# Mean and variance of row tiles 4 and 6 made by ScalarE in two accumulating passes, in the first stage of a fused attention and feed-forward kernel

## The chip, the cores and the metric

The kernel runs on all 8 cores of one Trainium2 chip. The metric is device time in microseconds (us) of the slowest core. The kernel before took 540.79 us, the median of 3 runs (539.93 to 551.51). Each core works alone: four batches of 2048 rows are split over four pairs of cores, and both cores of a pair compute the keys and values of all 2048 rows of their batch, but queries and outputs only for their own 1024.

## The reference

```python
x = x + _layernorm(_L0_attn_ref(_layernorm(x), wq_a, q_a_norm_w, wq_b, wkv_a, kv_a_norm_w, wkv_b, wo))
x = x + _layernorm(_L0_ffn_ref(_layernorm(x), W, b, lora_A, lora_B, gate_w, gate_b))
# _layernorm(x): (x - mean) / sqrt(var + 1e-5), over the last axis (2048), no weights
# attention, x is [4, 2048, 2048], 16 heads of 128 (64 plain, 64 rotary), latent ranks of 64:
q   = rms_norm(x @ wq_a) @ wq_b
ckv = x @ wkv_a                        # 64 latent columns and 64 rotary key columns
kv  = rms_norm(ckv[..., :64]) @ wkv_b
softmax(q k' * 128**-0.5) v, then @ wo
```

What the change touches is the innermost `_layernorm(x)`, ahead of the attention: mean and variance of each of the 2048 rows of a core, over 2048 float32 values. The feed-forward part is a dense layer with a two-of-eight low-rank update.

## The kernel before, in words

The program is written by hand with one instruction stream for each engine and semaphores between them. It has three stages. The change is in the first.

**Stage one: normalise, transpose, project.** The 2048 rows of a core are 16 row tiles (`RT_F`) of 128 rows by 2048 values. Tiles are loaded in float32 by SyncE (1024 KB each) into `NXT = 6` buffers `xtmp`; tile rt+6 is asked for when tile rt has been normalised. The load of tile rt has its own count, `d_x[rt % 6]`. For each tile:

- `ln_stats` on VectorE (DVE): four `bn_stats` of 128x512 (L1022) and one `bn_aggr` (L1029) give mean and variance in `mv[rt % 4]`, and add 1 to the semaphore `v_stat`;
- `inv_std` on ScalarE (ACT): a Ln (L843) and an Exp (L846) of 128x1 make 1/sqrt(var + eps) in `rstd`;
- the normalised tile `lnb` in bf16 is made by VectorE in one `tensor_scalar` (L1037), or, for the tiles of `ACT_NORM = (6, 7, 10, 11, 14)`, by ScalarE in one pass over 128x2048 (L866), after VectorE made a 128x1 bias (L1045);
- TensorE (PE) transposes it in 16 matmuls against the identity (L468) into two PSUM tiles `psP`, and ScalarE copies each half to `slab` (`slab_out`, L855).

After every four tiles (`GR = 4`, a group) TensorE projects the slab in 16 matmuls of `project_a` (psA, L482) and 16 of `project_b` (psB, L490). `project_a(g)` waits until the slab copies of its group are done. RMS statistics (`square`, `squares`, `inv_rms`), rotary keys (`rope_keys`, L1058 to L1061) and latents (`latents`) follow on the engines in turn.

**The order of the work** is written out, not planned. VectorE does in step rt: `ln_stats(rt + 2)`, then `norm(rt)` or nothing, then a bias for a tile of `ACT_NORM`, then group work. In step rt = 6 it also does `rope_keys(0)`, then waits for `d_wq` and scales the query weights `wqbaug_b` by the norm weight (L1116), and in step 7 it goes on with `ln_stats(9)` and `latents(0)`. ScalarE does in step rt: `inv_std(rt + 2)`, a `norm(rt + 1)` if the tile is its own, a `square`, `slab_out(rt)`, and group work. So `slab_out(7)` stands behind `inv_std(9)` in ScalarE's queue, and `inv_std(9)` waits for `ln_stats(9)`.

**Loads of weights** are issued by GpSimd (POOL), which also casts them to bf16. It paces them by `v_stat`: `wqkva` at 2, `wqnt`, `wknt`, `cosk`, `sink` at 4, and `wqbaug` (L427) at 6, followed in its queue by copies of the rotary tables within SBUF (L431), four memsets and `brow`:

```python
            pl.wait_ge(v_stat, 6)
            pl.dma_start(out=wq3[:, :, 128:384],
                         in_=wqbaug_d.rearrange("p (a c) -> p a c", c=256)).then_inc(d_wq, 16)
            pl.wait_ge(d_rope, 32)
...
                if rt == GR + 2:
                    ve.wait_ge(d_wq, 16)
```

**Stage two** is the attention: 512 units of scores (L587), exponentials on ScalarE (L933) and attention matmuls (L613), with query making and projections in between, ordered by a planner. **Stage three** is the second normalisation and the feed-forward part, bound by TensorE (L775, L622). The change touches neither.

Of the kernel before, what the change touches and what calls it, by code (L numbers as in the profile page):

```python
# [7 lines left out]
F32 = mybir.dt.float32  # L8
BF16 = mybir.dt.bfloat16
AF = mybir.ActivationFunctionType  # L10
# [3 lines left out]
D = 2048  # L14
# [44 lines left out]
NXT = 6  # L59
NST = 4  # L60
NLN = 4
ACT_NORM = (6, 7, 10, 11, 14)
X_USES = [("R", 0), ("M", 0), ("M", 1), ("R", 1), ("C", 0), ("R", 2), ("C", 1)]
X_AT = {use: k for k, use in enumerate(X_USES)}
N_X = len(X_USES)

# [69 lines left out]
def build_full():  # L136
# [24 lines left out]
    with contextlib.ExitStack() as ST:  # L161
        E = ST.enter_context

        def sem(name):
            return E(nc.semaphore(name))
# [59 lines left out]
        one = Stretch(nc, d0, SB_HI)  # L225
# [7 lines left out]
        mv = [one.take(f"mv{i}", [128, 2], F32) for i in range(NST)]  # L233
        rstd = [one.take(f"rstd{i}", [128, 1], F32) for i in range(NST)]
        nbias = [one.take(f"nbias{i}", [128, 1], F32) for i in range(NST)]
        xtmp = [one.take(f"xtmp{i}", [128, D], F32) for i in range(NXT)]
        lnb = [one.take(f"lnb{i}", [128, D]) for i in range(NLN)]
        slab = [one.take(f"slab{i}", [128, RT_F * 512]) for i in range(2)]

# [43 lines left out]
        d_wqk, d_wv, d_ident = sem("d_wqk"), sem("d_wv"), sem("d_ident")  # L283
        d_rows, d_wqkva = sem("d_rows"), sem("d_wqkva")
        d_x = [sem(f"d_x{i}") for i in range(NXT)]
        d_wo, d_agw, d_bcat = sem("d_wo"), sem("d_agw"), sem("d_bcat")
        d_wt = [sem(f"d_wt{t}") for t in range(RT_F)]
        d_xr = [sem(f"d_xr{i}") for i in range(NX)]
# [5 lines left out]
        v_wq, v_stat = sem("v_wq"), sem("v_stat")  # L294
# [25 lines left out]
        def ln_at(rt):  # L320
            if rt in ACT_NORM:
                return a_ln, ACT_NORM.index(rt) + 1
            return v_ln, rt + 1 - len([a for a in ACT_NORM if a < rt])

# [509 lines left out]

        @blk.scalar
        def _scalar(ac):
            def inv_std(rt):
                i2 = rt % NST
                ac.wait_ge(v_stat, rt + 1)

                if rt >= NST:
                    ac.wait_ge(*ln_at(rt - NST))
                ac.activation(rstd[i2][:, :], mv[i2][:, 1:2], AF.Ln,  # L843
                              bias=eps_b[:, 0:1]).then_inc(a_lnrs, 1)
                ac.wait_ge(a_lnrs, rt + 1)
                ac.activation(rstd[i2][:, :], rstd[i2][:, :], AF.Exp,  # L846
                              scale=-0.5).then_inc(a_rstd, 1)
# [13 lines left out]
            def norm(rt):  # L861
                i2 = rt % NST
                ac.wait_ge(v_nb, ACT_NORM.index(rt) + 1)

                ac.wait_ge(t_T, 2 * (rt - NLN + 1))
                ac.activation(lnb[rt % NLN][:, :], xtmp[rt % NXT][:, :], AF.Identity,  # L866
                              bias=nbias[i2][:, 0:1], scale=rstd[i2][:, 0:1]).then_inc(a_ln, 1)
# [39 lines left out]

            ac.wait_ge(p_eps, 2)
            inv_std(0)
            inv_std(1)  # L910
            for rt in range(RT_F):
                g = rt // GR - 1
                if rt + 2 < RT_F:
                    inv_std(rt + 2)

                if rt + 1 in ACT_NORM:
                    norm(rt + 1)
                if g >= 0 and rt % GR == 1:
                    square(g)
                slab_out(rt)  # L920
                if g >= 0 and rt % GR == 1:
                    inv_rms(g)
                if rt == GR + 3:
                    merge_out(0)
                    merge_out(1)
                if g >= 1 and rt % GR == 2:
                    latents_out(g - 1)
# [89 lines left out]
        def _vector(ve):  # L1017
            def ln_stats(rt):
                i2 = rt % NST
                ve.wait_ge(d_x[rt % NXT], 16 * (rt // NXT + 1))  # L1020
                for i in range(4):
                    n = vs.after(ve.bn_stats(st6[i2][:, i * 6:(i + 1) * 6],  # L1022
                                             xtmp[rt % NXT][:, i * 512:(i + 1) * 512]))
                ve.wait_ge(vs.sem, n)

                if rt >= NST:
                    ve.wait_ge(a_lnrs, rt - NST + 1)
                    ve.wait_ge(*ln_at(rt - NST))
                ve.bn_aggr(mv[i2][:, :], st6[i2][:, :]).then_inc(v_stat, 1)  # L1029

            def norm(rt):
                i2 = rt % NST
                ve.wait_ge(a_rstd, rt + 1)

                if rt >= NLN:
                    ve.wait_ge(t_T, 2 * (rt - NLN + 1))
                ve.tensor_scalar(lnb[rt % NLN][:, :], xtmp[rt % NXT][:, :], mv[i2][:, 0:1],  # L1037
                                 rstd[i2][:, 0:1], ALU.subtract, op1=ALU.mult).then_inc(v_ln, 1)
# [37 lines left out]
            def queries(k, ps_a, ps_b, ps_c, first=False):  # L1076
# [20 lines left out]
                rotary(odd, slice(64, 128))  # L1097

            ln_stats(0)
            ln_stats(1)  # L1100
            for rt in range(RT_F):
                g = rt // GR - 1
                if rt + 2 < RT_F:
                    ln_stats(rt + 2)
                if rt not in ACT_NORM:
                    norm(rt)
                if rt + 1 in ACT_NORM:
                    norm_bias(rt + 1)
                if 0 <= g < 2 and rt % GR == 2:
                    rope_keys(g)  # L1110
                if 0 <= g < 2 and rt % GR == 3:
                    latents(g)
                if rt == GR + 2:
                    ve.wait_ge(d_wq, 16)
                    ve.wait_ge(d_small, 48)
                    ve.tensor_scalar(wq3[:, :, 128:384], wq3[:, :, 128:384], qnw_b[:, 0:1], None,  # L1116
                                     ALU.mult).then_inc(v_wq, 1)
# [39 lines left out]
            def wo_piece(q, c, ps):  # L1157
                k = CHUNKS.index((q, c))
                ve.wait_ge(t_W, k + 1)
                ve.tensor_copy(y_s[q][:, c * 512:(c + 1) * 512], ps).then_inc(v_y0, 1)  # L1160
                ve.wait_ge(v_y0, k + 1)
                return vs.after(ve.bn_stats(st6b[q][:, c * 6:(c + 1) * 6],
                                            y_s[q][:, c * 512:(c + 1) * 512]))

            def wo_stats(q, ps, c):
                ve.wait_ge(t_W, 4 * q + c + 1)
                return vs.after(ve.bn_stats(st6b[q % 2][:, c * 6:(c + 1) * 6],
                                            ps[:, c * 512:(c + 1) * 512]))
# [32 lines left out]
            for i in range(2 * NH):  # L1201
# [13 lines left out]
                if i in CHUNK_AT:  # L1215
                    n = wo_piece(*CHUNK_AT[i], ps)
# [40 lines left out]
            def ff_stats(q, c):  # L1257
                ve.wait_ge(t_F, 4 * q + c + 1)
                return vs.after(ve.bn_stats(st6f[q % 2][:, c * 6:(c + 1) * 6],  # L1259
                                            psF[:, c * 512:(c + 1) * 512]))  # L1260
# [27 lines left out]
            for q in range(RT_O):  # L1288
                for c in range(4):
                    n = ff_stats(q, c)  # L1290
# [6 lines left out]
                if q + 2 < RT_O:  # L1297
                    for c in range(4):
                        n = wo_stats(q + 2, psW, c)
# [81 lines left out]
```

## Time and profile before

| | |
|---|---|
| median of 3 runs | 540.79 us |
| lowest, highest | 539.93, 551.51 us |
| the profiled execution's own time | 539.62 us |
| its span (core 2, the slowest) | 538.1 us |
| spans of the 8 cores | 533.8 to 538.1 us |
| granted TensorE clock of core 2 | 0.964 of full |
| share of the span that VectorE, ScalarE, TensorE are busy | 56%, 62%, 84% |

The span runs from the first to the last instruction of the core; the time of an execution holds a little around it (539.62 against 538.1 us). Rows of a timeline give the start, the busy time, the engine and the line of `kernel.py`, and in brackets how long the engine had been idle before and what ended that idle time.

### The profile page before, as it was taken

To read this page: it belongs to the slowest core of one execution; us is meant where nothing else is said; L and a number is where in the kernel's file an instruction comes from. 1 tells how busy PE (TensorE), PEld (TensorE's weight loads), DVE (VectorE), ACT (ScalarE), POOL (GpSimd) and SP (SyncE) were. 2 spreads that over 40 slices of the span, in tenths; PEclk is the share of its full clock that TensorE was granted. 3 is DMA by queue.
4 is the path that set the end of the run, shared out by engine and by line. 5 is a ranking of instruction groups with operands and counts; after the bars stand their busy time and mean duration, and the time that the engine had idled before them with its cause. 6 is when DMAs were issued, how large, how long until landed. Compare 5 with 4: busy or idle time off the path is not lost.

```text
span 538.1 us, 10150 instructions; the slowest of 8 cores (533.8 to 538.1 us)
## 1 busy us (share of the span) xinstructions
PE 450.1 (84%) x3925; PEld 246.9 (46%) x3995; DVE 303.2 (56%) x560; ACT 332.2 (62%) x349; POOL 26.4 (5%) x46
## 2 busy tenths in 40 slices
PE   0228577898898998999999999999999999999692
PEld 0224344345555555555555555644444444444341
DVE  3668786535333443445554565457686866768613
ACT  1335779479999999999999999603131230313112
POOL 3231000044000000000000000000000000000000
PEclk9999697899999999999999999899999999999987
DMA  8999540039999993003000017292432423121212
GB/s 228 264 261 317 202 157 2 0 22 154 176 183 175 160 180 48 12 11 90 12 11 11 12 12 166 51 231 103 117 139 58 160 56 99 79 40 78 41 79 78
DMA packets 36832, 57.49 MB, mean 107 GB/s; under 512 B 27888, under 2 KB 28400, under 8 KB 32688
## 3 DMA queue, kind: packets, MB, share of 16 engines
q1 hardware_dynamic: 30832, 40.64, 26.9%
q0 software_dynamic: 5952, 16.19, 18.5%
q8 instruction: 32, 0.52, 0.4%
q14 instruction: 16, 0.13, 0.1%
HBM read 57.82 MB, written 8.39 MB: 123 GB/s over the span
## 4 chain that ended last, share of the span: by engine, by line
PE 44%; ACT 42%; DMA 5%; DVE 4%; issue 3%; SPq 1%; DVEq 0%; ACTq 0%
ACT eS L933 38%; PE psF L775 21%; PE psW L622 8%; DMA xtmp<-x_full 5%; PE psA L482 4%; PE psB L490 3%; PE psS L587 2%; PE psP L468 2%; PE psW L766 1%; ACT slab L855 1%; DVE st L1022 1%; PE psF L786 1%; PE psO L613 1%; PE psO L622 1%; SPq L335 1%
## 5 line engine op out<-in xcount | busy, mean ns | idle before, releaser
L933 ACT ACTIVATE eS<-psS 128x1536 bf16<-128x1536 f32 x171 | 230.3, 1628 | 9.8 <-PE psS L587 8.0
L587 PE MATMUL psS<-QX,cT 128*128 128x512 bf16 x485 | 134.7, 383 | 16.3 <-ACT eS L933 13.3
L775 PE MATMUL psF<-Wt,lnT 128*128 128x512 bf16 x501 | 115.9, 385 | 5.8 <-ACT psF L986 5.4
L613 PEld LDWEIGHTS psO<-cK,eS 128*128 128x128 bf16 x2048 | 88.0, 98 | 47.8 <-issue 12.0
L613 PE MATMUL psO<-cK,eS 128*128 128x65 bf16 x2048 | 95.9, 194 | 1.3 <-ACT eS L933 0.3
L775 PEld LDWEIGHTS psF<-Wt,lnT 128*128 128x128 bf16 x512 | 50.4, 99 | 66.5 <-issue 10.0
L587 PEld LDWEIGHTS psS<-QX,cT 128*128 128x128 bf16 x512 | 38.4, 98 | 53.3 <-ACT eS L933 27.1
L468 PE MATMUL psP<-ident_b,lnb 128*128 128x128 bf16 x256 | 23.2, 258 | 41.6 <-DVE lnb L1037 32.7
L1022 DVE BATCH_NORM_STATS2 st<-xtmp 128x6 f32<-128x512 f32 x64 | 39.5, 678 | 16.7 <-DMA xtmp<-x_full 16.7
L622 PE MATMUL psW<-wo_b,woL 128*128 128x512 bf16 x188 | 41.9, 379 | 4.1 <-ACT a_sb L970 4.0
L1259 DVE BATCH_NORM_STATS2 st6f<-psF 128x6 f32<-128x512 f32 x32 | 21.4, 693 | 41.2 <-PE psF L790 27.6
L855 ACT ACTIVATE slab<-psP 128x1024 bf16<-128x1024 f32 x32 | 30.9, 1017 | 18.0 <-PE psP L468 17.8
L468 PEld LDWEIGHTS psP<-ident_b,lnb 128*128 128x128 bf16 x256 | 19.9, 117 | 47.2 <-issue 45.5
L970 ACT ACTIVATE a_sb<-psW 128x136 f32<-128x136 f32 x8 | 2.3, 283 | 59.4 <-PE psW L766 59.4
L1125 DVE RECIPROCAL rec<-psO 128x4 f32<-128x4 f32 x32 | 5.8, 183 | 55.8 <-PE psO L613 55.5
L622 PEld LDWEIGHTS psW<-wo_b,woL 128*128 128x128 bf16 x192 | 18.4, 98 | 25.7 <-issue 4.4
L1074 DVE TENSOR_TENSOR QX<-u_s,t_s 64x512 bf16<-64x512 f32 x32 | 22.0, 687 | 2.5 <-DVE t_s L1092 0.5
L482 PE MATMUL psA<-slab,wqkva_b 128*128 128x512 bf16 x60 | 20.1, 505 | 3.9 <-ACT slab L855 3.6
L1160 DVE COPY y_s<-psO 128x512 f32<-128x512 f32 x8 | 5.5, 692 | 28.1 <-PE psO L622 28.1
L1177 DVE BATCH_NORM_STATS2 st6c<-xr 128x6 f32<-128x512 f32 x32 | 19.8, 680 | 0.6
L986 ACT ACTIVATE psF<-bias_s 128x1536 f32<-128x1536 f32 x7 | 10.2, 1455 | 15.5 <-DVE xr L1276 15.5
L1276 DVE SCALAR_TENSOR_TENSOR xr<-psF,rstdf,xr 128x2048 f32<-128x2048 f32 (+1 forms) x11 | 19.2, 1762 | 0.0
(119 smaller groups left out, 394.2 us busy)
## 6 DMA issues: line engine op xcount, KB each, us to landing
xtmp<-x_full SPq DMA_DIRECT2D x16, 1024.0 KB, 12.8
Wt<-wt POOLq DMA_DIRECT2D x16, 512.0 KB, 53.5
xr<-x_full SPq DMA_DIRECT2D x8, 1024.0 KB, 6.7
out<-xr SPq DMA_DIRECT2D x7, 1024.0 KB, 3.9
wo_b<-wo POOLq DMA_DIRECT2D x1, 4096.0 KB, 31.5
wqkva_b<-wqkva POOLq DMA_DIRECT2D x1, 1024.0 KB, 14.7
out<-xr SPq DMA_DIRECT2D x4, 256.0 KB, 3.4
bias_s<-brow SPq DMA_DIRECT2D x1, 768.0 KB, 4.4
```

The costliest lines, as they stand in the source:

```text
L468: mm = te.matmul(psP[half][:, t * 128:(t + 1) * 128], lnb[rt % NLN][:, tt * 128:(tt + 1) * 128], ident_b[:, :], start=True, stop=True)
L482: mm = te.matmul(psA[:, :], wqkva_b[:, t * 256:t * 256 + 128], slab[g % 2][:, t * 512:(t + 1) * 512], start=(t == 0), stop=(t == RT_F - 1) ...
L587: mm = te.matmul(psS[buf(e)][:, j * 512:(j + 1) * 512], cT[:, kt * 128:(kt + 1) * 128], QX[i % NQX][:, :], start=True, stop=True)
L613: mm = te.matmul(psO[0][:, t * 65:(t + 1) * 65], eS[e % NE][:, j * 512 + t * 128:j * 512 + (t + 1) * 128], cK[:, kt * 65:(kt + 1) * 65], s ...
L622: mm = te.matmul(ps[:, cols], woL[p][:, q * 128:(q + 1) * 128], wo_b[:, p * D + c * 512:p * D + (c + 1) * 512], start=(p == 0), stop=(p == ...
L775: te.matmul(psF[:, c * 512:(c + 1) * 512], lnT2[q % 2][:, t * 128:(t + 1) * 128], Wt_sb[t][:, c * 512:(c + 1) * 512], start=(t == 0 and (q ...
L855: ac.activation(slab[rt // GR % 2][:, :].rearrange("p (t r) -> p t r", r=512)[:, half * 8:(half + 1) * 8, rt % GR * 128:(rt % GR + 1) * 12 ...
L933: ac.activation(eS[e % NE][:, 0:n], psS[buf(e)][:, 0:n], AF.Exp, scale=SCALE).then_inc(a_exp, 1)._wait_ge(t_S, e + 1)
L1022: n = vs.after(ve.bn_stats(st6[i2][:, i * 6:(i + 1) * 6], xtmp[rt % NXT][:, i * 512:(i + 1) * 512]))
L1074: ve.tensor_tensor(dst[64:128, :], u_s[rows, :], t_s[rows, :], ALU.add).then_inc(v_qx, 1)
L1177: n = vs.after(ve.bn_stats(st6c[q % 2][:, c * 6:(c + 1) * 6], xr[q % NX][:, c * 512:(c + 1) * 512]))
L1259: return vs.after(ve.bn_stats(st6f[q % 2][:, c * 6:(c + 1) * 6], psF[:, c * 512:(c + 1) * 512]))
```

## The change

ScalarE makes mean and variance of the two tiles of `ACT_STAT = (4, 6)`; VectorE's `ln_stats` returns at once for them. For each, ScalarE makes one pass over 128x2048 with Identity and an accumulator output (the sum), a 128x1 operation for the negative mean and one for the mean, a second pass with Square and that bias and an accumulator output (the sum of squared deviations), and a 128x1 operation for the variance, then the Ln and Exp as before. The passes write a scratch tile `pass_b`. ScalarE's waits on `v_stat` for other tiles are counted down by the tiles left out. GpSimd's waits on `v_stat` (2, 4 and 6) are not in the diff.

```diff
+ACT_STAT = (4, 6)
...
+        sums = one.take("sums", [128, 3], F32)
+        pass_b = one.take("pass_b", [128, D])
...
+        a_mean, a_var = sem("a_mean"), sem("a_var")
...
         @blk.scalar
         def _scalar(ac):
+            def stats(rt):
+                n, i2 = 3 * ACT_STAT.index(rt), rt % NST
+                ac.wait_ge(d_x[rt % NXT], 16 * (rt // NXT + 1))
+                ac.wait_ge(*ln_at(rt - NST))
+                ac.activation(pass_b[:, :], xtmp[rt % NXT][:, :], AF.Identity,
+                              accum_out=sums[:, 0:1]).then_inc(a_mean, 1)
+                ac.wait_ge(a_mean, n + 1)
+                ac.activation(sums[:, 1:2], sums[:, 0:1], AF.Identity,
+                              scale=-1.0 / D).then_inc(a_mean, 1)
+                ac.wait_ge(a_mean, n + 2)
+                ac.activation(mv[i2][:, 0:1], sums[:, 0:1], AF.Identity, scale=1.0 / D)
+                ac.activation(pass_b[:, :], xtmp[rt % NXT][:, :], AF.Square,
+                              bias=sums[:, 1:2], accum_out=sums[:, 2:3]).then_inc(a_mean, 1)
+                ac.wait_ge(a_mean, n + 3)
+                ac.activation(mv[i2][:, 1:2], sums[:, 2:3], AF.Identity,
+                              scale=1.0 / D).then_inc(a_var, 1)
+
             def inv_std(rt):
                 i2 = rt % NST
-                ac.wait_ge(v_stat, rt + 1)
+                if rt in ACT_STAT:
+                    stats(rt)
+                    ac.wait_ge(a_var, ACT_STAT.index(rt) + 1)
+                else:
+                    ac.wait_ge(v_stat, rt + 1 - len([a for a in ACT_STAT if a < rt]))
...
             def ln_stats(rt):
                 i2 = rt % NST
+                if rt in ACT_STAT:
+                    return
                 ve.wait_ge(d_x[rt % NXT], 16 * (rt // NXT + 1))
```

## Rows read from the trace of the kernel before

**Rows 1.** The page: busy time of VectorE over the span.

```profile
PE 450.1 (84%) x3925; PEld 246.9 (46%) x3995; DVE 303.2 (56%) x560; ACT 332.2 (62%) x349; POOL 26.4 (5%) x46
```

**Rows 2.** The chain that ended last: start us, us, engine, tile and line.

```profile
63.77 5.71 PE psA L482 x15
...
87.44 4.15 PE psA L482 x15
```

**Rows 3.** Timeline of VectorE in stage one, in order of time.

```profile
26.54 2.47 DVE L1022 BATCH_NORM_STATS2 st<-xtmp 128x6 f32<-128x512 f32 x4 [2.61 <-DMA xtmp<-x_full]
...
32.41 2.47 DVE L1022 BATCH_NORM_STATS2 st<-xtmp 128x6 f32<-128x512 f32 x4 [1.70 <-DMA xtmp<-x_full]
35.13 0.26 DVE L1029 BATCH_NORM_AGGREGATE mv<-st 128x2 f32<-128x24 f32 x1 [0.24 <-DVE st L1022]
...
39.07 2.47 DVE L1022 BATCH_NORM_STATS2 st<-xtmp 128x6 f32<-128x512 f32 x4 [2.07 <-DMA xtmp<-x_full]
...
43.22 2.46 DVE L1022 BATCH_NORM_STATS2 st<-xtmp 128x6 f32<-128x512 f32 x4
...
51.93 0.68 DVE L1061 TENSOR_TENSOR cT<-u_s,t_s 64x512 bf16<-64x512 f32 x1
56.84 0.74 DVE L1116 TENSOR_SCALAR wqbaug_b<-wqbaug_b,qnw_b 64x2048 bf16<-64x2048 bf16 x1 [4.23 <-DMA wqbaug_b<-wqbaug]
57.51 2.46 DVE L1022 BATCH_NORM_STATS2 st<-xtmp 128x6 f32<-128x512 f32 x4
60.21 0.26 DVE L1029 BATCH_NORM_AGGREGATE mv<-st 128x2 f32<-128x24 f32 x1 [0.24 <-DVE st L1022]
...
74.01 0.69 DVE L1058 TENSOR_TENSOR u_s<-psA,cosk_b 64x512 f32<-64x512 f32 x1 [0.76 <-PE psB L490]
```

**Rows 4.** Timeline of ScalarE in stage one, in order of time.

```profile
25.30 1.94 ACT L855 ACTIVATE slab<-psP 128x1024 bf16<-128x1024 f32 x2 [1.64 <-PE psP L468]
...
32.08 1.94 ACT L855 ACTIVATE slab<-psP 128x1024 bf16<-128x1024 f32 x2 [1.82 <-PE psP L468]
...
38.37 1.94 ACT L855 ACTIVATE slab<-psP 128x1024 bf16<-128x1024 f32 x2 [2.24 <-PE psP L468]
42.20 0.29 ACT L843 ACTIVATE rstd<-mv,eps_b 128x1 f32<-128x1 f32 x1 [1.89 <-DVE mv L1029]
...
46.62 1.94 ACT L855 ACTIVATE slab<-psP 128x1024 bf16<-128x1024 f32 x2 [3.83 <-PE psP L468]
...
48.97 2.09 ACT L866 ACTIVATE lnb<-xtmp,nbias,rstd 128x2048 bf16<-128x2048 f32 x1
...
60.62 0.29 ACT L843 ACTIVATE rstd<-mv,eps_b 128x1 f32<-128x1 f32 x1 [0.88 <-DVE mv L1029]
...
61.12 1.92 ACT L855 ACTIVATE slab<-psP 128x1024 bf16<-128x1024 f32 x2
```

**Rows 5.** Timeline of GpSimd: the issue of the query weights.

```profile
35.94 1.34 POOL L427 DMA_DIRECT2D wqbaug_b<-wqbaug  x1 [10.35 <-DVE mv L1029]
```

**Rows 6.** SyncE's queue: the issue of x tile 7, and its time to landing.

```profile
24.00 0.33 SPq L335 DMA_DIRECT2D xtmp<-x_full  x1
...
xtmp<-x_full SPq DMA_DIRECT2D x1, 1024.0 KB, 18.5
```

**Rows 7.** DMA issues of GpSimd: count, KB, us from issue to landing; last, core 1.

```profile
wqbaug_b<-wqbaug POOLq DMA_DIRECT2D x1, 256.0 KB, 20.7
cosk_b<-cosk POOLq DMA_DIRECT2D x1, 256.0 KB, 9.5
...
DMA to landing us min/median/max: 19.0/19.0/19.0
```

**Rows 8.** DMA queues, 42 to 58 us: packets, MB, share of the 16 engines.

```profile
q1 hardware_dynamic: 633, 4.62, 84.5%
q0 software_dynamic: 634, 0.51, 18.6%
```

**Rows 9.** Timeline of TensorE: the transposes of tile 7.

```profile
58.97 1.92 PE L468 MATMUL psP<-ident_b,lnb 128*128 128x128 bf16 x16 [4.11 <-ACT slab L855]
```

## The prediction

> **What bounds the kernel now.** I read the page first: VectorE is busy 56% of the span and ScalarE 62% [rows 1], averages over three stages, so they say nothing yet about stage one. The chain of waits comes next. It passes through stage one by way of the projections, and `project_a(1)`, the second group's, starts at 63.77 [rows 2]. Whatever moves that start moves the end, unless a later wait takes the movement up. The reader should therefore ask of each step what it does to 63.77.
>
> Then the timeline of VectorE. Up to 43 us it waits for x: the statistics of tiles 4, 5 and 6 began at 26.54, 32.41 and 39.07, each when its tile had landed, after 2.61, 1.70 and 2.07 us of idling [rows 3]. In this stretch VectorE has time to spare. From 57.51 on it hasn't: between 57.51 and 74.01 the only idle time that ends in work of another engine is 0.76 us, for psB [rows 3].
>
> Between the two stands one wait that the diff does not mention. After `rope_keys(0)`, whose last instruction ends at 51.93 + 0.68 = 52.6, VectorE idles 4.23 us until the query weights have landed, and scales them at 56.84 [rows 3]. The statistics of tile 9 follow at 57.51 and are aggregated by 60.21 + 0.26 = 60.47. ScalarE takes them at 60.62 and starts `slab_out(7)` at 61.12 [rows 4]. The transposes of tile 7 began at 58.97 and took 1.92 us for 16 [rows 9], so the first half was there at about 60.0: the weights, and not the transposes, release this slab copy, by 61.12 - 60.0 = 1.1 us. The copy ends at 61.12 + 1.92 = 63.04, and `project_a(1)` starts 0.73 us later. So the landing of the query weights (56.84) and the start of `project_a(1)` (63.77) are tied: 6.93 us apart, with no slack in between.
>
> **The change part by part.**
>
> *Removed from VectorE:* two times 2.47 for the four `bn_stats`, 0.24 of waiting and 0.26 for the aggregate, some 5.9 us [rows 3]. It lies where VectorE waits for loads anyway. Without tile 4, VectorE normalises tile 2 earlier, then waits for tile 5, whose landing (32.41) is set by the DMA queue. The end of group 0 follows from tile 5 and stays. Without tile 6 it normalises tile 4 right after tile 3, then waits for tile 7. That tile was asked for at 24.00 and landed 18.5 us later, at 42.5 [rows 6], where its statistics began at 43.22 [rows 3]. The gain is 43.22 - 42.6 = 0.6 us, and it ends at `rope_keys(0)`, which waits for psB, and then at the weights. I take 0 for all of it. If the cover (the loads) were gone, the whole 5.9 us would count.
>
> *Added to ScalarE:* per tile two passes over 128x2048 and three operations of 128x1, each dependent one behind a semaphore. The nearest row for a pass is the norm of 128x2048, 2.09 us; for a small one the Ln, 0.29 [rows 4]. Three small ones, with 0.1 each for the four hand-offs (the gap from Ln to Exp, an estimate from the 0.50 us between 60.62 and 61.12), give 2 x 2.09 + 3 x 0.29 + 0.4 = 5.45 us. No row shows what the accumulator output adds; between nothing and one more small operation per pass, that is 5.45 to 6.0. I take 5.7. A gain is excluded, as nothing is taken off ScalarE.
>
> Tile 4: ScalarE is free at 25.30 + 1.94 = 27.24 and the tile has landed by 26.5. Passes to 32.9, Ln and Exp to 33.4, and `slab_out(2)` starts there and not at 32.08: 1.4 us late, done at 35.4. Who waits: the transposes of tile 3, but these need tile 3 normalised, and `slab_out(3)` starts at 38.37 after 2.24 us of idling [rows 4]. It is covered. Tile 6: ScalarE is free at 38.37 + 1.94 = 40.3, the tile has landed at 39.07. Passes to 46.0, Ln and Exp to 46.5, and `slab_out(4)` starts at 46.62, released by TensorE, before which ScalarE idled 3.83 us [rows 4]. It just fits; at 6.0 us a pair it is 0.2 late. Behind it ScalarE is busy without a break up to `slab_out(6)`, so that lateness would reach the transposes of tile 7, where it has 1.1 us before it counts. 0 now, bounds 0 and +0.5. That cover grows if the weights come late.
>
> *Moved, though the diff does not show it:* GpSimd issues the query weights when `v_stat` reaches 6. The count is now short of tiles 4 and 6: tiles 0 to 3 make 4, tile 5 the fifth, and tile 7 the sixth. (The wait at 4, for tile 3, stays.) Before, the sixth was tile 5's, aggregated at 35.13 + 0.26 = 35.39, and the issue followed at 35.94 [rows 3, 5]. Now it is tile 7's: from 42.6, 2.97 us, so 45.6, and with the same 0.55 us the issue is at 46.1. That is 10.2 us later. The copies of the rotary tables, the memsets and `brow` go with it. Their readers come after the last group's transposes, so behind `project_a(2)` at 87.44 [rows 2]; issued by 49 and taking even 20.7 us, they are there by 70. If that cover were gone they would cost what the weights cost, as they are issued just behind them. The weights are not covered, as VectorE already waits for them.
>
> When do they land? This transfer took 20.7 us here and 19.0 on core 1 [rows 7], for 256 KB, because it shares the 16 DMA engines with x: from 42 to 58 us x had 84.5% of their time and this queue 18.6%, in 634 packets against 633 [rows 8]. The packets go in turns, and a small one waits for a large one of x. Moved by 10 us it meets x again: tiles 10, 11, 12 and 13 are still asked for (tile 13 when ScalarE has normalised tile 7, near 58), and x moves some 4.62 MB in 16 us, 3.5 us a tile, so the queue of x is not empty before 63 or 64. From below, the same 256 KB of `cosk` landed in 9.5 us [rows 7]: 46.1 + 9.5 = 55.6, in time. From above, 46.1 + 20.7 = 66.8. I take the row of the same transfer, at its quickest core because the tail meets an emptying queue: 46.1 + 19.0 = 65.1. It landed at 35.94 + 20.7 = 56.6 before. The landing moves by 8.5 us.
>
> From there on nothing takes it up. VectorE scales, makes statistics of tile 9, ScalarE waits, `slab_out(7)`, `project_a(1)`: all the terms are as before, and `project_a(1)` starts at 72.3. Behind it VectorE's backlog of tiles 9 to 15 starts 8.5 us late too, and the one gap there is 0.76 us, for psB, which is as late itself. TensorE waits longer ahead of `project_a(1)`; the two groups in the chain took 5.71 and 4.15 us [rows 2], so a colder clock is worth 0 to +1.6. I take 0: TensorE had already idled 4.11 us ahead of tile 7's transposes [rows 9], and the 5.71 behind them is the slowest kind in this chain.
>
> **Sum:** 0 (VectorE) + 0 (ScalarE) + 8.5 (weights) + 0 (clock) = +8.5 us. The profiled execution goes from a span of 538.1 to 546.6 and from 539.62 to 548.1; the median of the runs stands 1.2 above that execution, so 540.8 + 8.5 = **549.3 us**. The forecast's own range, with landings from 61.5 to 66.8 and the small bounds: 545.5 to 551.5.
>
> **The rivals.**
>
> *B, the weights still come in time (not slower).* Place: the same wait. For it: `cosk`, as large, took 9.5 us with x queued. Against it: this transfer itself took 19.0 and 20.7 on the two cores read. If it lands before 52.6, even the 4.23 us of now are gone, and 1.1 us is gained until the transposes of tile 7 bind; with ScalarE's bound that is 540.8 - 1.1 = 539.7 us, up to 540.8 if it lands by 56.6. It decides at a latency under 10.5 us. The Trainium skill's page "DMA: Bandwidth & Descriptors", section "Anatomy of one DMA — SWDGE (gpsimd) path", puts a transfer at 2.0 us plus its bytes over 436 GB/s; for 256 KB that would be an estimate of 2.6 us, a landing at 48.7, and so this rival. The trace has 20.7 for that same transfer, with x in the queues, and I go by it. Chance 0.13.
>
> *C, over 2% slower.* Place: the same wait, then TensorE. The weights take the full 20.7 us or a little more, because x is asked for sooner and its queue is never shorter, and `project_a(1)` runs cold: 10.2 + 1.6 = 11.8, so 552.6 us. It decides from a landing at about 66 with a cold clock, or 67.5 without. Against it: x holds the DMA engines to itself from 42 to 51 and gets ahead, so the tail should be lighter. Chance 0.13.
>
> *D, the freed VectorE time counts.* If stage one were bound by VectorE before 43 us too, 5.9 us are gained: 534.9 us. Against it: three waits for x in a row. Chance 0.04.
>
> **How the numbers follow.** The forecast has 0.70, B 0.13, C 0.13, D 0.04. The range 543 to 552.5 us leaves out B and D and part of C, some 2 in 10. A change of over 2% is one of over 10.8 us, to below 530 or above 551.6; about what a measurement of this kernel can tell from no change. Faster needs twice what D gives: 0.02. Slower is C and the forecast's top end: 0.16. Within 2%: 0.82.
>
> **What would show it.** In the profile after: GpSimd's L427 at 46 (not 36) and released by tile 7; VectorE idle ahead of L1116 for 12 us and not 4.23; L1116 at 65; `project_a(1)` at 72, and from there every part as long as before. ScalarE: two passes of about 2.1 us each at 27 and 40, `slab_out(4)` at 46.6 to 46.8. I am wrong if L1116 starts by 58 (B), if its wait is over 14 us (C), if `slab_out(4)` is over 1 us late (the passes cost more), or if `project_a(2)` has made up some of what `project_a(1)` lost.

## The result and the profile after

The changed kernel took 542.22 us, the median of 9 runs, against 539.94 for the kernel before in 9 runs, the three named above among them. The ratio is 1.0047, with a 95% interval of 1.0028 to 1.0067: it is slower by 0.5%, some 2.5 us. By the 2% bound that is no change, and the sign is beyond the noise. These two medians use all runs; the ratio, and every time and ratio further down, leaves out runs in which cores of a die were throttled. The profiled execution took 542.94 us with a span of 541.4 on core 2, which was the slowest before too (538.1), so the two can be laid side by side.

The forecast was 549.3 us, in a range from 543.0 to 552.5. The sign came as forecast, and the weights are where the time goes; but 8.5 us were forecast and 2.5 measured, so the time lies outside the range.

VectorE in the changed kernel, core 2, stage one (start us, busy us, engine, line, and in brackets idle time and what ended it):

```profile
31.81 2.47 DVE L1050 BATCH_NORM_STATS2 st<-xtmp 128x6 f32<-128x512 f32 x4 [7.84 <-DMA xtmp<-x_full]
34.52 0.27 DVE L1057 BATCH_NORM_AGGREGATE mv<-st 128x2 f32<-128x24 f32 x1 [0.24 <-DVE st L1050]
34.70 2.54 DVE L1065 TENSOR_SCALAR lnb<-xtmp,mv,rstd 128x2048 bf16<-128x2048 f32 x2
41.44 2.47 DVE L1050 BATCH_NORM_STATS2 st<-xtmp 128x6 f32<-128x512 f32 x4 [4.20 <-DMA xtmp<-x_full]
...
50.18 0.69 DVE L1089 TENSOR_TENSOR cT<-u_s,t_s 64x512 bf16<-64x512 f32 x1
60.08 0.74 DVE L1144 TENSOR_SCALAR wqbaug_b<-wqbaug_b,qnw_b 64x2048 bf16<-64x2048 bf16 x1 [9.22 <-DMA wqbaug_b<-wqbaug]
60.75 2.46 DVE L1050 BATCH_NORM_STATS2 st<-xtmp 128x6 f32<-128x512 f32 x4
```

The freed time is there to see, as idling: 7.84 us ahead of tile 5's statistics and 4.20 ahead of tile 7's, where three waits of 1.70 to 2.61 us stood [rows 3]. The wait for the query weights grew from 4.23 to 9.22 us, and the scaling starts at 60.08 instead of 56.84, 3.24 us later.

GpSimd's issue of these weights, and below it the time to landing:

```profile
44.97 0.98 POOL L432 DMA_DIRECT2D wqbaug_b<-wqbaug  x1 [19.86 <-DVE mv L1057]
...
DMA to landing us min/median/max: 14.9/14.9/14.9
```

The issue moved from 35.94 [rows 5] to 44.97, released now by the statistics of tile 7 (aggregated at 44.15). But the transfer took 14.9 us and not 20.7 [rows 7], which gave back 5.8 of the 9.0 us.

ScalarE, and the start of `project_a(1)` on TensorE:

```profile
37.34 1.94 ACT L881 ACTIVATE slab<-psP 128x1024 bf16<-128x1024 f32 x2 [1.81 <-PE psP L473]
39.17 1.91 ACT L846 ACTIVATE pass_b<-xtmp 128x2048 bf16<-128x2048 f32 x1
40.97 0.20 ACT L846 ACTIVATION_READ_ACCUMULATOR pass_b<-xtmp 128x1 f32 x1
...
41.67 1.99 ACT L853 ACTIVATE pass_b<-xtmp,sums 128x2048 bf16<-128x2048 f32 x1
43.56 0.19 ACT L853 ACTIVATION_READ_ACCUMULATOR pass_b<-xtmp,sums 128x1 f32 x1
...
44.19 0.30 ACT L869 ACTIVATE rstd<-mv,eps_b 128x1 f32<-128x1 f32 x1
44.58 0.20 ACT L872 ACTIVATE rstd<-rstd 128x1 f32<-128x1 f32 x1
44.86 1.94 ACT L881 ACTIVATE slab<-psP 128x1024 bf16<-128x1024 f32 x2
...
64.36 1.92 ACT L881 ACTIVATE slab<-psP 128x1024 bf16<-128x1024 f32 x2
```

```profile
67.01 4.56 PE L487 MATMUL psA<-slab,wqkva_b 128*128 128x512 bf16 x15 [6.87 <-ACT slab L881]
```

The statistics of a tile cost ScalarE 44.19 - 39.17 = 5.02 us, and end just ahead of `slab_out(4)`, which on this core shows no idle time any more where 3.83 us stood [rows 4]; on the others it shows 0 to 1.42 us. From the scaling on, all is as before: 60.08 to 67.01 is 6.93 us, the same 6.93 as from 56.84 to 63.77 [rows 2, 3]. `project_a(1)` is 3.24 us later and the span 3.3 us longer. On all eight cores of the changed kernel `project_a(1)` follows the scaling by 6.55 or 6.93 us, so the weights release it everywhere; in the kernel before that distance was 6.55 to 7.69 us.

The same over the 8 cores of the profiled executions, read from the same kinds of rows (means, us; a start is that of the first row of a group):

| | before | after |
|---|---|---|
| start of tile 5's statistics | 32.84 | 32.76 |
| from there to `project_a(0)` | 8.14 | 7.70 |
| `project_a(0)` to `project_a(1)` | 22.54 | 25.81 |
| `project_a(1)` to `project_a(2)` | 23.15 | 23.18 |
| first exponential at | 106.71 | 109.23 |

So there are two differences and not one: +3.27 us through the weights, and a small one of the other sign, -0.44 us, ahead of `project_a(0)`, which no step of the prediction has.

### The profile page after: what moved, and what is told of

It is laid out like the page before. It is cut to its first block, busy times and chain, and to the rows that moved or that the text cites. A ratio compares the mean times of both kernels' runs of the same rounds, so it can differ in the third digit from the quotient of the medians.

```text
span 541.4 us, 10156 instructions; the slowest of 8 cores (534.8 to 541.4 us)
## 1 busy us (share of the span) xinstructions
PE 447.8 (83%) x3925; PEld 245.4 (45%) x3995; DVE 297.7 (55%) x550; ACT 340.9 (63%) x363; POOL 26.0 (5%) x46
## 4 chain that ended last, share of the span: by engine, by line
ACT 41%; PE 39%; DMA 9%; DVE 6%; issue 3%; DVEq 0%; SPq 0%; ACTq 0%; POOLq 0%
ACT eS L959 39%; PE psF L780 21%; PE psW L627 8%; DMA xtmp<-x_full 6%; DVE st L1050 3%; DMA wqbaug_b<-wqbaug 3%; PE psA L487 2%; PE psS L592 2%; PE psW L771 1%; PE psB L495 1%; PE psF L791 1%; ACT slab L881 1%; PE psO L618 1%; PE psO L627 1%; PE psP L473 1%
## 5 line engine op out<-in xcount | busy, mean ns | idle before, releaser
L1050 DVE BATCH_NORM_STATS2 st<-xtmp 128x6 f32<-128x512 f32 x56 | 34.5, 678 | 21.1 <-DMA xtmp<-x_full 21.1
L996 ACT ACTIVATE a_sb<-psW 128x136 f32<-128x136 f32 x8 | 2.3, 284 | 58.7 <-PE psW L771 58.7
L1153 DVE RECIPROCAL rec<-psO 128x4 f32<-128x4 f32 x32 | 5.8, 183 | 55.4 <-PE psO L618 55.2
L487 PE MATMUL psA<-slab,wqkva_b 128*128 128x512 bf16 x60 | 17.9, 460 | 8.8 <-ACT slab L881 8.6
L1012 ACT ACTIVATE psF<-bias_s 128x1536 f32<-128x1536 f32 x7 | 10.2, 1455 | 15.5 <-DVE xr L1304 15.5
L963 ACT ACTIVATE rstdc<-mvc,eps_b 128x1 f32<-128x1 f32 x8 | 2.5, 308 | 26.8 <-DVE mvc L1211 26.8
```

Source lines behind the costliest of these rows:

```text
L487: mm = te.matmul(psA[:, :], wqkva_b[:, t * 256:t * 256 + 128], slab[g % 2][:, t * 512:(t + 1) * 512], start=(t == 0), stop=(t == RT_F - 1) ...
L1050: n = vs.after(ve.bn_stats(st6[i2][:, i * 6:(i + 1) * 6], xtmp[rt % NXT][:, i * 512:(i + 1) * 512]))
```

## The experiments

Labels in brackets name the kernels. Each ratio is against the kernel before, run beside it on the same chip; (e1) to (e4), (e5) to (e8) and (e9) to (e11) were measured in three groups, on three chips.

**The weights' lateness alone, and the change without it.** Four kernels, in each of which one line differs, GpSimd's wait ahead of the query weights. Theory W says that the late weights are the whole loss, theory P that ScalarE's passes cost time of their own:

```diff
-            pl.wait_ge(v_stat, 6)
+            pl.wait_ge(v_stat, 5)    # (e1) on the changed kernel
+            pl.wait_ge(v_stat, 8)    # (e2) on the kernel before; 7 in (e3), 9 in (e4)
```

Expected of (e1): 

> The changed kernel with GpSimd's wait before the query weights set to v_stat 5 instead of 6, so that tile 5's statistics release the issue again (near 35 us, as before the change). Theory W (the late weights are the whole loss): the landing is back near 56 us with a latency of 19 to 21 us, VectorE's wait ahead of the scaling is 4 to 6 us (VectorE arrives earlier by about 1 us), project_a(1) starts at 63 to 64 us, and the time is that of the kernel before within 0.2%, against 1.0047 for the change. Theory P (ScalarE's passes cost time of their own): the ratio stays at 1.003 or more although the weights land as before, and slab_out(4) is late.

Expected of (e2): 

> The kernel before with that wait set to v_stat 8, so that tile 7's statistics release the issue (46.2 us instead of 35.4) while VectorE still makes all statistics. Theory W: all of the loss of the change is here without any of its passes: landing latency 13 to 15 us as in the changed kernel, landing near 61 us, project_a(1) 3.5 to 5 us later than 63.8, ratio 1.006 to 1.009, a little more than the change since the issue is 1 us later. Theory P: ratio 1.000 to 1.002. Rival on the latency, L (it is short in the changed kernel because of the changed order of x loads, not because of the time of the issue): the latency stays at 19 to 21 us, landing at 67 us, ratio near 1.018.

Expected of (e3): 

> The kernel before with that wait set to v_stat 7, released by tile 6 (near 42 us). If latency falls with the time of the issue (x gets ahead while this queue is idle), 16 to 18 us, landing at 58.5 to 60 us, project_a(1) near 65.5 to 67 us. If the latency is fixed at 20 us for this kernel: landing at 62.5 us, project_a(1) at 69.5 us.

Expected of (e4): 

> The kernel before with that wait set to v_stat 9, released by tile 8 (near 50 us). With a latency that falls with the time of the issue, 10 to 12.5 us, landing at 61.5 to 63.5 us, project_a(1) near 68.5 to 70.5 us, the time 5 to 6.5 us up. With a fixed latency: landing at 71 us, the time 14 us up.

Measured (issue, latency and scaling as the range over the 8 cores, us; the rest as the mean over them; (e2) and (e4) ran 4 times and twice, the others 8 times or more):

| kernel | issue | latency | scaling starts | `project_a(0)` to (1) | ratio, 95% interval |
|---|---|---|---|---|---|
| before | 35.0 to 37.9 | 19.0 to 20.7 | 54.2 to 57.8 | 22.54 | 1 |
| changed | 45.0 to 47.4 | 11.2 to 14.9 | 56.8 to 61.1 | 25.81 | 1.0047 (1.0028 to 1.0067) |
| (e1) changed, at 5 | 35.2 to 38.6 | 19.2 to 21.0 | 55.5 to 58.5 | 22.68 | 0.9980 (0.9968 to 0.9992) |
| (e3) before, at 7 | 42.6 to 45.1 | 10.1 to 14.9 | 54.5 to 58.7 | 23.33 | 1.0011 (0.9995 to 1.0028) |
| (e2) before, at 8 | 47.2 to 50.1 | 9.7 to 13.5 | 57.4 to 63.7 | 26.19 | 1.0086 (1.0072 to 1.0100) |
| (e4) before, at 9 | 51.1 to 53.7 | 5.7 to 10.2 | 57.1 to 62.5 | 25.27 | 1.0092 (1.0069 to 1.0115) |

With the issue back (e1), the loss is gone, although ScalarE still makes its passes; with the issue late and no pass (e2), the loss is there, and it is larger, as the issue is later still. That settles it for theory W and against P: what lost time is one semaphore count that the statistics had been feeding. In (e1) the time is even a little under that of the kernel before, which W does not explain.

(e3) and (e4) missed what I expected of them on the side of too long a latency. In (e3) the transfer is issued 7.3 us later than in the kernel before (means over the cores), and the scaling starts at the same time, 56.5 us in the mean of both, where I expected landings of 58.5 to 60 us. In (e4) the latency was 5.7 to 10.2 us and not 10 to 12.5, and `project_a(1)` started at 64.1 to 69.1 us and not at 68.5 to 70.5; the time, 5.0 us up, fell at the edge of what I expected. Rival L, that the changed order of x loads shortened the transfer, falls with (e2) and (e3), where that order is the old one and the latency short too.

The 0.8 us that (e3) loses between the projections does not come through the scaling, which starts as before. The memsets behind the weights in GpSimd's queue moved too, and one of them, of 128x2048, met a normalisation on VectorE. Core 2 of (e3):

```profile
47.08 2.77 DVE L1037 TENSOR_SCALAR lnb<-xtmp,mv,rstd 128x2048 bf16<-128x2048 f32 x1
...
46.96 1.81 POOL L439 MEMSET brow_b<- 128x2048 bf16 x1
```

This pass takes 1.34 us elsewhere; it took 2.76 or 2.77 on all eight cores of (e3). In the kernels here 24 such passes start while this memset runs and have over 0.2 us of it left, and each ends 1.08 us after the memset does; `bn_stats` beside it keep their 2.47 us. In the kernel before, five cores have such a pass (1.37 to 2.02 us); in the changed one the memset falls on statistics, and none has. No run here takes the memset away, so that the 1.4 us of this pass are the 0.8 is likely and not shown.

**What the transfer waits for.** The DMA queues in windows of 2 us, q1 the x loads and q0 GpSimd's (packets, MB, share of 16 engines). Kernel before, core 2, 42 to 44 us, then 44 to 46:

```profile
q1 hardware_dynamic: 85, 0.64, 91.7%
q0 software_dynamic: 79, 0.04, 15.6%
...
q1 hardware_dynamic: 84, 0.60, 85.2%
q0 software_dynamic: 86, 0.04, 18.4%
```

Changed kernel, core 2, 52 to 54 us:

```profile
q1 hardware_dynamic: 59, 0.38, 62.7%
q0 software_dynamic: 240, 0.19, 54.5%
```

(e3), core 0, 52 to 54 us:

```profile
q0 software_dynamic: 333, 0.33, 76.7%
q1 hardware_dynamic: 36, 0.22, 45.6%
```

While x is queued deep, the two take turns: 79 packets against 85, 86 against 84. One of x carries about 7.5 KB and one of the weights 0.5, so the weights crawl. The weights are 512 packets. While they passed, from the first to the last of them, 500 to 586 packets of x went by on each core of the kernel before, which is one for one, and 217 to 378 on those of the changed kernel. While q0 is idle, x gets ahead: tiles 9 and 10 landed at 48.9 and 51.5 us on core 2, and at 51.0 and 55.2 before (tile 10 was also asked for 6 us sooner). A tile is asked for only when another has been normalised, so from 51.5 us on only one or two loads of x were under way there, where it had been two to four during the transfer in the kernel before. In the windows from 52 to 54, 209 of the 240 packets and 217 of the 333 are the weights'; the rest belongs to what stands behind them in the queue. In the Trainium skill, the page "DMA: Bandwidth & Descriptors", section "Queues, rings and completion order", says that a DMA engine goes round robin between the queue rows *that have work*, packet by packet; by that rule the first pair of windows is the case of two full queues and the others that of one running dry, and the trace agrees with both.

Turn-taking is not all of it. Kernel before, core 2, 36 to 41 us, right behind the issue at 35.94, has x and no packet of q0:

```profile
q1 hardware_dynamic: 223, 1.63, 102.2%
```

The first packet of the weights passed 4.6 to 5.4 us after the issue on the cores of the kernel before and 2.1 to 3.1 us after it on those of the changed one. So of the mean latency, 19.9 us before and 13.2 after, 2.5 us went ahead of the first packet and 4.3 behind it. What holds up the first packet is not shown; it comes sooner where less of x is under way.

(e8) measures the transfer alone. It stands on (e6), below, in which the scaling stands behind the last tile's step:

```diff
-            pl.wait_ge(v_stat, 6)
+            pl.wait_ge(v_stat, 14)
```

> The kernel before with the scaling late and GpSimd's wait for the query weights at v_stat 14 (tile 13, near 80 us), when no x is in flight. It measures the transfer alone. If the latency of 11 to 21 us is the company of the x loads, it falls to 3 to 5 us; if it is the transfer's own (64 rows, 512 pieces), it stays above 10 us. The time: as the second kernel of this call, since the weights are there by 90 us and are first wanted at 99 us.

Core 2 of (e8), the issue at 78.56 us, with the time to landing last:

```profile
wqbaug_b<-wqbaug POOLq DMA_DIRECT2D x1, 256.0 KB, 4.4
```

It took 4.3 to 5.3 us over the cores, the first packet 1.4 to 2.1 us after the issue, and the ratio is 0.9991 (0.9964 to 1.0019). So of the 20.7 us, 16 were company. By the fit that the Trainium skill's page "DMA: Bandwidth & Descriptors" has in its section "Anatomy of one DMA — SWDGE (gpsimd) path", an estimate would be 2.6 us; the trace has 4.4 without any x in flight.

**The wait taken out of the way.** VectorE's wait and scaling go behind the last tile, on the changed kernel (e5) and on the kernel before (e6):

```diff
-                if rt == GR + 2:
-                    ve.wait_ge(d_wq, 16)
-                    ...
+            ve.wait_ge(d_wq, 16)             # behind the loop over rt
+            ve.wait_ge(d_small, 48)
+            ve.tensor_scalar(wq3[:, :, 128:384], ...).then_inc(v_wq, 1)
...
                 if half == 0:
-                    ac.wait_ge(v_wq, 1)
+                    ac.wait_ge(d_small, 48)
```

Expected of (e5): 

> The changed kernel with the scaling of the query weights, and VectorE's wait for them, moved from step 6 to behind the last tile's step (VectorE idles there 8.5 us), and ScalarE's wait on it in the merge replaced by one on the small loads. GpSimd still issues at v_stat 6, near 46 us. Theory W: the late weights then cost nothing: project_a(1) starts 1 to 1.5 us earlier than in the kernel before, at about 62.5 us, as the transposes of tile 7 release slab_out(7); ratio 0.996 to 0.998. If something else in the change costs time, the ratio stays above that of the next kernel by 0.003 or more.

Expected of (e6): 

> The kernel before with the same move. Expected by theory W: the same as the kernel above, 0.996 to 0.998, since in neither does VectorE bind before 50 us. By rival D (VectorE's freed 5.9 us count once the weights are out of the way) this one is 0.003 to 0.01 slower than the one above.

Measured: (e5) ratio 0.9942 (0.9903 to 0.9980); (e6) ratio 0.9993 (0.9966 to 1.0021). (e6) missed: I expected 2 to 4 thousandths off and there is nothing to be seen. `project_a(0)` to `project_a(1)` went from 22.54 to 22.37 us only. The 1.1 us that the weights held up `slab_out(7)` were those of core 2, and of cores 0 and 4 like it: there TensorE idles 1.53 to 1.89 us ahead of `project_a(1)` in the kernel before, on the other five only 0.51 to 0.70, and in (e6) 0.51 to 0.94 on all. (e5) gained more than W allows. The difference between the two, 0.005, lies in what rival D had asked for, 0.003 to 0.01, though their intervals touch; run again as (e10), (e5) has 0.9963 (0.9951 to 0.9976).

**ScalarE's room.** (e7) is (e5) with one more pass over tile 6, its result unused:

```diff
+                if rt == 6:
+                    ac.activation(pass_b[:, :], xtmp[rt % NXT][:, :], AF.Identity).then_inc(a_more, 1)
+                    ac.wait_ge(a_more, 1)
```

> The first kernel of this call with one more pass over tile 6 on ScalarE (1.9 us, result unused). ScalarE's room before slab_out(4) is 0.3 to 0.8 us after the change, and it is busy without a break from there to slab_out(6). Theory: slab_out(4) starts 1.3 to 1.8 us later, the transposes of tile 7 and project_a(1) as well, and the time is 1.0 to 1.8 us (0.002 to 0.0035) above the first kernel's. If ScalarE is not what sets project_a(1) there: no difference.

ScalarE in (e7), core 3: the last small operations of the statistics and the slab copy behind them, with no idle time between:

```profile
47.25 0.29 ACT L872 ACTIVATE rstd<-mv,eps_b 128x1 f32<-128x1 f32 x1
47.64 0.20 ACT L875 ACTIVATE rstd<-rstd 128x1 f32<-128x1 f32 x1
47.75 1.92 ACT L884 ACTIVATE slab<-psP 128x1024 bf16<-128x1024 f32 x2
```

In (e5), core 3, the same copy still idled 1.04 us, released by TensorE:

```profile
46.45 1.02 ACT L881 ACTIVATE slab<-psP 128x1024 bf16<-128x1024 f32 x1 [1.04 <-PE psP L473]
```

The time is 538.97 us against 537.39 of (e5), 1.6 more, and within the 1.0 to 1.8 expected; the ratios, 0.9985 (0.9961 to 1.0008) and 0.9942, have intervals that overlap, so the trace has to bear it: `project_a(0)` to `project_a(1)` is 23.11 us against 21.93 in (e5) and 22.27 in (e10), and the copy's idle time is gone on all eight cores, where (e5) had 0 to 1.58 us. The change itself costs nothing here, but it leaves ScalarE less room than one more pass of 1.9 us needs.

**Where the small gain comes from.** (e1) against the kernel before, and (e5) against (e6), each show a gain that belongs to the statistics' move. Rival D says: VectorE's freed time. Theory G says: VectorE stops at fixed places of its program, and with fewer instructions these come to lie elsewhere. It came from rows of VectorE. In stage one of the kernel before, it stops at two places on all eight cores (core 2 here):

```profile
35.66 1.35 DVE L1037 TENSOR_SCALAR lnb<-xtmp,mv,rstd 128x2048 bf16<-128x2048 f32 x1 [0.27 <-issue]
...
83.57 0.26 DVE L1029 BATCH_NORM_AGGREGATE mv<-st 128x2 f32<-128x24 f32 x1 [0.62 <-DVE st L1022]
```

"issue" is idle time that nothing in the profile ends, and 0.62 stands where every other such row has 0.24 [rows 3]. Neither is there in the changed kernel. (e6) has three instructions fewer ahead of the second place, and its stop is three instructions further on (core 2):

```profile
82.40 1.35 DVE L1037 TENSOR_SCALAR lnb<-xtmp,mv,rstd 128x2048 bf16<-128x2048 f32 x1 [0.28 <-PE psP L468]
```

So it seems to go with the count of instructions, waits among them. Counted in VectorE's program, with the first stop ahead of the wait before its row, the two places are 128 instructions apart, and the trace goes on so: at multiples of 128 further on, VectorE stops again. Kernel before, core 2, 256 and 384 instructions behind the second place; every other row of these two lines has at most 0.10 us of idling there that its own engine ends:

```profile
243.55 0.69 DVE L1162 BATCH_NORM_STATS2 st6b<-y_s 128x6 f32<-128x512 f32 x1 [0.46 <-DVE y_s L1160]
...
309.55 1.41 DVE L1074 TENSOR_TENSOR QX<-u_s,t_s 64x512 bf16<-64x512 f32 x2 [0.46 <-DVE t_s L1092]
```

The test puts the count back and leaves the work out, on (e5) as (e9) and on (e1) as (e11):

```diff
                 if rt in ACT_STAT:
+                    for _ in range(9):
+                        ve.wait_ge(d_x[0], 16)
                     return
```

`ln_stats` of a tile is 9 instructions: a wait, four `bn_stats`, three waits, a `bn_aggr`.

Expected of (e9): 

> The changed kernel with the scaling late, and in place of each tile's statistics left out of VectorE's program (9 instructions per tile: three waits, four bn_stats, a wait and a bn_aggr, less what they are, so 9) stand 9 waits on a semaphore that is long satisfied. Theory G (in the kernel before, VectorE stops for 0.3 to 0.4 us at two fixed places of its program, which belong to the count of instructions and not to the data; the shorter program moves them to places that cost nothing): the stop is back ahead of the normalisation of tile 3, the stretch from the start of tile 5's statistics to project_a(0) is 8.1 us again instead of 7.7, project_a(1) to project_a(2) 23.2 instead of 22.6, and the time is 0.7 to 1.2 us above the kernel without the waits. Rival D (VectorE's freed busy time is what gains): no difference to the kernel without the waits, 7.7 and 22.6 us.

Expected of (e10), which is (e5) once more: 

> The changed kernel with the scaling late, once more beside the one above, for their difference: ratio 0.994 to 0.997 against the kernel before, and by theory G 0.0013 to 0.0022 below the kernel with the waits, by rival D equal.

Expected of (e11): 

> The changed kernel with the query weights issued at v_stat 5, and the same 18 waits. By theory G the gain of the kernel without them (ratio 0.998) goes: 0.9995 to 1.001. By rival D it stays at 0.998.

VectorE in (e11), core 7, both places:

```profile
38.37 0.26 DVE L1059 BATCH_NORM_AGGREGATE mv<-st 128x2 f32<-128x24 f32 x1 [0.24 <-DVE st L1052]
38.89 2.64 DVE L1067 TENSOR_SCALAR lnb<-xtmp,mv,rstd 128x2048 bf16<-128x2048 f32 x2 [0.26 <-issue]
...
87.09 0.26 DVE L1059 BATCH_NORM_AGGREGATE mv<-st 128x2 f32<-128x24 f32 x1 [0.61 <-DVE st L1052]
```

and in (e10), core 0, without the waits, the first of them, and the stop 18 instructions behind that of (e6), ahead of the normalisation of the last tile:

```profile
37.67 0.26 DVE L1057 BATCH_NORM_AGGREGATE mv<-st 128x2 f32<-128x24 f32 x1 [0.24 <-DVE st L1050]
37.85 2.53 DVE L1065 TENSOR_SCALAR lnb<-xtmp,mv,rstd 128x2048 bf16<-128x2048 f32 x2
...
89.63 1.35 DVE L1065 TENSOR_SCALAR lnb<-xtmp,mv,rstd 128x2048 bf16<-128x2048 f32 x1 [0.29 <-issue]
```

| kernel | tile 5's statistics to `project_a(0)` | `project_a(1)` to (2) | ratio, 95% interval |
|---|---|---|---|
| before | 8.14 | 23.15 | 1 |
| (e1) | 7.70 | 23.14 | 0.9980 (0.9968 to 0.9992) |
| (e11) = (e1) with 18 waits | 8.11 | 23.12 | 1.0006 (0.9998 to 1.0015) |
| (e6) | 8.13 | 23.19 | 0.9993 (0.9966 to 1.0021) |
| (e10) = (e5) again | 7.70 | 22.59 | 0.9963 (0.9951 to 0.9976) |
| (e9) = (e5) with 18 waits | 8.13 | 23.07 | 0.9982 (0.9972 to 0.9992) |

With the 18 waits both stops are back. In (e11) they have the old 0.27 and 0.62 us to a hundredth, on all eight cores; in (e9) the second stands where (e6) has it, with 0.28 us. The gain goes: wholly in (e11), and in (e9) by 0.0019 or 1.0 us, where 0.0018 stay. (e9) and (e10) ran side by side, and their two columns differ by 0.43 + 0.48 = 0.91 us, nearly all of that 1.0. It is not the waits' own time: nine of them stand between two normalisations that take 2.60 to 2.64 us together with them and 2.53 without. VectorE does no statistics of tiles 4 and 6 in (e1), (e5), (e9), (e10) or (e11), so the larger part of the gain is not its freed time.

Three things stay open. (e9) and (e6) have their stops in the same places and differ in where the statistics are made; (e9) is ahead by 0.0011, with intervals that overlap, and in no stretch clearly: `project_a(0)` to (1) is 22.0 us in it and 22.4 in (e6), but (e5) and (e10), the same kernel, differ by as much (21.9 and 22.3). The second stop cost nothing with the scaling in its old place: (e1) lacks it too, and its stretch from `project_a(1)` to (2) is not shorter than in (e11). And between (e1) and (e11), measured on two chips, the ratios differ by 0.0026 or 1.4 us, of which the first column has 0.41.

## Why the prediction missed

- **The bound: right.** The weights released the chain on core 2, and 6.93 us from scaling to `project_a(1)` stood before and after. That there was no slack was right for cores 0, 2 and 4; the others had some, as (e6) shows.
- **VectorE's 5.9 us worth nothing: right in kind, short by a term.** They became idling ahead of x, as said. That leaving instructions out moves a stop of VectorE off a place that counted was in no step; it gave 0.44 us ahead of `project_a(0)`.
- **ScalarE's passes worth nothing: right.** 5.02 us for a tile against 5.7 taken, below the lower bound of 5.45, since the pass without a bias takes 1.91 us and a small operation 0.20 and not 0.29. `slab_out(4)` was not late; (e7) shows that the cover ends within one more pass.
- **The issue 10.2 us later: right,** 9.03 measured, released by tile 7 as worked out. x was 1.2 us earlier in this execution. That the memsets go with it was said; that a memset can double the time of a VectorE pass beside it (e3) was in no step, and it is luck that in the changed kernel it met none.
- **The latency of 19.0 us kept: the step that failed.** It measured 14.9 on core 2 and 11.2 to 14.9 on all, and the landing moved by 3.2 us and not 8.5. The prediction took a latency from a row as if it belonged to the transfer, which alone takes 4.4 us (e8). The rest is x's: a wait ahead of the first packet, 5.4 us on core 2 before and 3.0 after, and then turns with x, which last while x has packets queued on the same engines, 15.3 us before and 11.9 after. I had argued that x's queue would not be empty before 63 us, which held, and missed that it would be thinner by then, as x had run ahead by what this queue had left it. The sentence against rival C said just that, "the tail should be lighter", and was given 1.7 us where it was worth 5.8. The 633 packets against 634 [rows 8] did not show turns over the whole 16 us either: on core 2 they were 67 of x against 173 from 50 to 52 us, and 78 against 16 from 56 to 58. The lower end, 9.5 us from `cosk`, held the value; the forecast's own range left it out, with a landing of 61.5 us, or a latency of 15.4, that comes from no row (and gives 545.7 us, not 545.5).
- **The clock, 0: right in sum.** `project_a(1)` ran 4.56 us on core 2 instead of 5.71, and `project_a(2)` 5.23 instead of 4.15.
- **The starting point.** 0.9 of the 7.1 us between forecast and result are the kernel before: 540.79 us was the median of three runs, 539.94 is that of nine.
- **Rivals.** None won. The time lay between the forecast and B. D was too large by far for its reason; most of what gain there was had another.

(e5) beats both kernels: 0.9942 and, run again as (e10), 0.9963 (0.9951 to 0.9976), some 2 us under the kernel before and short of 2%. It is the change with the wait that it had made worse moved to where nobody is behind it; about half of its gain is where the stops of VectorE fall (e9).

## What to carry to other kernels

When work moves between engines, list everyone who waits on the semaphore that it fed, the queues of loads above all: here a count of 6 that meant tile 5 came to mean tile 7, and that was the whole loss. What stands behind the moved work in a queue moves too: ask what it will run beside. The latency of a transfer in a busy stretch belongs to the company it meets, so don't move it with the transfer: ask what the other queue will hold at the new time, and bound the landing by the transfer alone. A wait for weights that are first read much later should stand where they are read: in the kernel before that was worth nothing to be seen (e6), but it takes the lateness out of the way. And a gain of a few thousandths after instructions were taken out may be the place of a stop and not the work: put the count back before naming a cause.

## What the runs showed of the hardware

- Two DMA queues with work share the engines packet by packet whatever the packets' sizes: 79 against 85 in 2 us, for 0.04 and 0.64 MB. 256 KB in pieces of 0.5 KB took 18.1 to 21.7 us when issued before 40 us, beside two to four loads of 1 MB, 5.7 to 15.3 when issued between 42 and 54 us, and 4.3 to 5.3 alone. The first packet came 4.1 to 5.5, 1.5 to 4.3 and 1.4 to 2.1 us after the issue.
- A ScalarE pass over 128x2048 with an accumulator output took 1.91 us (1.99 with a bias), plus a read of the accumulator of 0.19 to 0.20; the next dependent operation began 0.28 to 0.30 us after that read's start. Mean and variance in two passes took 5.02 us, where VectorE's `bn_stats` and aggregate took 2.97.
- A VectorE `tensor_scalar` of 128x2048, float32 to bf16, took 2.76 us instead of 1.34 where a GpSimd memset of 128x2048 bf16 had started 0.12 us ahead of it (e3, all cores); such a pass ended 1.08 us after the memset in each case here. `bn_stats` beside the same memset were not longer.
- VectorE stopped for about 0.35 us (0.53 from an aggregate to the next pass where 0.18 is usual) every 128 instructions of its program, waits counted, whatever these are; where it waited or was busy anyway, the stop does not show. That it is the supply of instructions is likely and was not shown; that 18 idle instructions, by moving the stops, cost some 1 us is.
